# Cross-attention stage with x prepared one batch further ahead, two buffers for x and for the value matrix, and fewer key transfers

### What is the reference?

```python
# x (16, 512, 512), ctx (16, 77, 512), 16 heads of 32, all fp32; W1 (512, 2048), W2 (2048, 512)
q = layernorm(x) @ Wq.T + bq;  k = ctx @ Wk.T + bk;  v = ctx @ Wv.T + bv
attn = softmax(q_heads @ k_heads.T / sqrt(32))          # per batch and head: 512 x 77
x = x + tanh(g0) * ((attn @ v_heads) @ Wo.T + bo)
h = layernorm(x) @ W1 + b1
h = h + (cos(p) * w_real + sin(p) * w_imag) * w_imag * sin(p + 0.1 * h) * 0.1
x = x + tanh(g1) * (relu(h) @ W2 + b2)
```

### Which lines change?

x gets a second buffer (x_odd beside x_in), v_diag too. x of batch b+3 is loaded in slot 2 of batch b, its statistics are taken in slot 3, it is normalised in slot 0 and turned in slot 2 of batch b+1, moved in slot 3 of b+1 and split in slots 0 and 1 of b+2, and its first queries are made in slot 3 of b+2. The keys of two groups come in one transfer per head row (8 key transfers a batch, 16 before); the values of a head lie side by side for both pairs in the scratch tensor. On TensorE chunks 0 and 1 of the transposed probabilities are made at the end of each odd slot, chunk 2 in the next even slot, 3 and 4 ahead of the next odd slot's scores. VectorE copies all five chunks, as before. The low part of the second group of heads is made in the next slot between the two minima. The last four output tiles go to pair_bank.

```diff
-    k_parts = nc.dram_tensor("k_scratch", [B, G, P, 2, M], F32).ap()
+    k_parts = nc.dram_tensor("k_scratch", [B, P, G, 2, M], F32).ap()
...
+        def turn_rows(dve, b, tiles):
+            for tile in tiles:
+                dve.wait_ge(normed, NT * b + tile + 1)
+                dve.transpose(x_rows[b % 2][:, tile, :], x_rows[b % 2][:, tile, :]).then_inc(blocks_turned, 1)
...
-        v_diag = sb(att, "v_diag", [P, 2, G // 2, NC, P])
+        v_diag = [sb(att, f"v_diag{i}", [P, 2, NC, HG, 2 * DH]) for i in range(2)]
+        x_odd = sb(att, "x_odd", [P, NT, D])
+        x_rows = [x_in, x_odd]
...
-        def load_keys(queue, b, g, loaded):
+        def load_keys(queue, b, pair, loaded):
             for j in range(HG):
                 rows = slice(j * DH, (j + 1) * DH)
-                queue.dma_start(k_diag[rows, g, :, j * M:(j + 1) * M].bitcast(F32), k_parts[b, g, rows])\
+                queue.dma_start(k_diag[rows, 2 * pair:2 * pair + 2, :, j * M:(j + 1) * M].rearrange("p g s m -> p (g s) m")
+                                .bitcast(F32),
+                                k_parts[b, rows, 2 * pair:2 * pair + 2].rearrange("p g s m -> p (g s) m"))\
                   .then_inc(loaded, 16)
-        def load_values(queue, b, second, loaded):
-            for j, c, p0, m0, n in pieces[second]:
-                queue.dma_start(v_diag[p0:p0 + n, second, :, c, j * DH:(j + 1) * DH],
-                                by_head(v_rows_all[bass.ds(M * b + m0, n)])[:, :, HG * second + j, :]).then_inc(loaded, 16)
+        def load_values(queue, b, loaded):
+            for second in range(2):
+                for j, c, p0, m0, n in pieces[second]:
+                    h = HG * second + j
+                    queue.dma_start(v_diag[b % 2][p0:p0 + n, second, c, j, :],
+                                    v_rows_all[bass.ds(M * b + m0, n), 2 * DH * h:2 * DH * (h + 1)]).then_inc(loaded, 16)
...
-                    sp.wait_ge(t_full, X_AT + KT)
-                    sp.dma_start(x_in[:, :, :], x_tiles[1]).then_inc(x_loaded, 16)
+                    sp.dma_start(x_odd[:, :, :], x_tiles[1]).then_inc(x_loaded, 16)
...
+                    sums(dve, 2, x_odd)
+                    values_sum(ROUNDS - 1, 0)
+                    statistics(dve, 2)
+                    values_sum(ROUNDS - 1, 1)
+                    normalise(dve, 2, x_odd)
+                    values_sum(ROUNDS - 1, 2)
...
+                    turn_rows(dve, 1, range(NT))
...
+                for b in range(B + 1):
+                    for g in range(G if b < B else 2):
+                        s = Slot()
+                        s.b, s.g, s.odd, s.score = b, g, g % 2 == 1, b < B
+                        s.pair = 2 * b + g // 2 - 1 if 2 * b + g // 2 >= 1 else None
+                        s.next_pair = s.pair + 1 if s.pair is not None and s.odd and s.pair + 1 < 2 * B else None
+                        if s.pair is None and s.odd:
+                            s.next_pair = 0
+                        s.queries = s.output = s.values = None
+                        if s.score and not (b == B - 1 and g == G - 1):
+                            s.queries = (*m.next(), h.next()[0])
+                        if g >= 2 and b >= 1:
+                            s.output = (b - 1, g - 2, *m.next())
+                        if g < 2 and b >= 2:
+                            s.output = (b - 2, g + 2, *m.next())
+                        if s.odd and s.pair is not None:
+                            s.values = [(*m.next(), h.next()[0]) for _ in range(2)]
...
+                    s.earlier_values = slots[i - 1].values if i else None
+                    s.queries_done = slots[i - 1].queries[0] if i and slots[i - 1].queries else None
...
-                def load_x(source):
-                    sp.dma_start(x_in[:, :, :], source).then_inc(x_loaded, 16)
-                def move_blocks(b, parity):
-                    sp.wait_ge(scores_full, 2 * G * (b - 1) + 2)
+                def load_x(b):
+                    for moved in blocks_moved:
+                        sp.wait_ge(moved, 16 * QUADS * (b - 2))
+                    sp.dma_start(x_rows[b % 2][:, :, :], x_tiles[b] if b < B else x1_tiles[b - B]).then_inc(x_loaded, 16)
...
-                        if g == 1 and place != AFTER:
-                            move_blocks(b + 1, 1 - parity)
-                        if g == 2 and place != AFTER:
-                            for moved in blocks_moved:
-                                sp.wait_ge(moved, 16 * QUADS * (b + 1))
-                            if b + 2 >= B:
-                                load_x(x1_tiles[b + 2 - B])
-                            else:
-                                load_x(x_tiles[b + 2])
-                        if g == 3 and place != FIRST:
-                            reload_residual(b, 0)
-                        if g < 3 and place not in (FIRST, SECOND):
-                            reload_residual(b - 1, g + 1)
-                        if place not in (LAST, AFTER):
-                            sp.wait_ge(scores_full, 2 * G * b + 2 * g + 2)
-                            load_keys(sp, b + 1, g, keys_loaded[g])
-                        if s.output:
-                            store_y(s.output[0], s.output[1], s.output[2])
-                        if s.values and place != AFTER and g == 1:
-                            sp.wait_ge(m_full, s.values[1][0])
-                            for second in range(2):
-                                load_values(sp, b, second, values_loaded[second])
...
+                for s in slots:
+                    b, g = s.b, s.g
+                    if g == 2:
+                        if b + 3 <= B:
+                            load_x(b + 3)
+                        if b == B - 1:
+                            for moved in blocks_moved:
+                                sp.wait_ge(moved, 16 * QUADS * B)
+                            sp.dma_start(x_in[:, :, :], x1_tiles[1]).then_inc(x_loaded, 16)
+                        if b + 1 < B:
+                            if b >= 1:
+                                sp.wait_ge(m_full, values_of[2 * b - 1][1][0])
+                            load_values(sp, b + 1, values_loaded[(b + 1) % 2])
+                    if g == 3 and b + 2 <= B:
+                        sp.wait_ge(scores_full, 2 * G * b + 2 * g + 1)
+                        move_blocks(b + 2)
+                    if g == 3 and b >= 1:
+                        reload_residual(b, 0)
+                    if g < 3 and b >= 2:
+                        reload_residual(b - 1, g + 1)
+                    if s.odd and b + 1 < B:
+                        sp.wait_ge(scores_full, 2 * G * b + 2 * g + 2)
+                        load_keys(sp, b + 1, g // 2, keys_loaded[g // 2])
+                    if s.output:
+                        store_y(*s.output[:3])
...
+                def transpose_probs(pair, c):
+                    n, bank = transposed(pair, c)
                     if c in (0, NC - 1):
-                        pe.wait_ge(probs_ready, 2 * G * b + 2 * (g + (c == NC - 1)) + 2)
-                    if not (isinstance(n, int) and n <= 2):
-                        pe.wait_ge(t_copied, n - 2)
+                        pe.wait_ge(probs_ready, 4 * pair + (4 if c else 2))
+                    if c >= 2:
+                        pe.wait_ge(t_copied, NC * pair + c - 1)
+                    elif pair:
+                        pe.wait_ge(late_copied, 2 * (pair - 1) + c + 1)
...
+                    pe.wait_ge(m_split, values[0][0] - 2)
                     for step in range(len(strips[0])):
+                        if step == 1:
+                            pe.wait_ge(m_split, values[1][0] - 2)
...
+                for s in slots:
+                    b, g = s.b, s.g
+                    if not s.score:
+                        block_output(*s.output)
+                        for c in LATE_C if s.odd else (NC - 1,):
+                            transpose_probs(s.pair, c)
+                    else:
+                        if s.odd and s.pair is not None:
+                            for c in LATE_C:
+                                transpose_probs(s.pair, c)
+                        for half in range(2):
+                            scores(b, g, half, s.queries_done)
+                        if s.queries:
+                            queries(b + (g == 3), (g + 1) % G, *s.queries[:2])
+                        if not s.odd and s.pair is not None:
+                            transpose_probs(s.pair, NC - 1)
                         if s.output:
-                            if g == 2:
-                                pe.wait_ge(m_split, last_heads)
-                            block_output(parity ^ (g >= 2), s.output[1], *s.output[2:])
-                        if s.queries and s.output_first:
-                            pe.wait_ge(x_split, NT * (b + 1))
-                            queries(1 - parity, 0, *s.queries[:2])
```

(177 more changed lines are left out.)

261 lines of the change are left out of this document (84 added, 177 removed).

### What does the profiler show before the change?

How to read it: one execution, slowest core, us unless ns; L and a number is a source line. 1 busy time by engine, 2 the same in 40 slices (tenths; PEclk the granted TensorE clock), 3 DMA queues, 4 the chain that set the end, 5 groups by cost and what they waited for, 6 DMA issues and landing times.

```text
span 2291.9 us, 29183 instructions
## 1 busy us (share of the span) xinstructions
PE 2143.9 (94%) x10321; PEld 1718.9 (75%) x10321; DVE 1457.4 (64%) x2521; ACT 1130.3 (49%) x3399; POOL 408.8 (18%) x331
## 2 busy tenths in 40 slices
PE   8877888887888889999999999999999999999999
PEld 7765566665666666788888888888888888888887
DVE  4566666675666665866666666665665665665654
ACT  3365455555555553644444444444444444444443
POOL 3032333332333333010010110110110110110110
PEclk9999899998999999999999999999999999999999
DMA  7434334434334443431231231231232221221210
GB/s 210 149 58 107 93 89 97 101 85 112 98 88 96 98 107 126 125 74 56 55 74 55 56 74 56 51 76 58 39 80 64 39 74 57 54 72 48 65 37 19
DMA packets 383938, 181.89 MB, mean 79 GB/s; under 512 B 305760, under 2 KB 320522, under 8 KB 383793
## 3 DMA queue, kind: packets, MB, share of 16 engines
q1 hardware_dynamic: 382433, 179.52, 31.2%
q0 software_dynamic: 928, 0.48, 0.1%
q10 hardware_dynamic: 432, 0.04, 0.0%
HBM read 106.34 MB, written 56.85 MB: 71 GB/s over the span
## 4 chain that ended last, share of the span: by engine, by line
PE 59%; DVE 1%; ACT 0%; issue 0%; ACTq 0%; DVEq 0%
PE pair_bank L56 30%; PE m_bank L56 30%; DVE w_split L1404 0%; DVE hidden L1438 0%; DVE turns L1434 0%; DVE sine L1431 0%; ACT relu L1364 0%; ACT hidden L1373 0%; ACT turns L1375 0%; DVE stats L180 0%; DVE relu L1421 0%; DVE x_in L205 0%; ACT sine L1380 0%; DVE residual L1446 0%; DVE mean L190 0%
## 5 line engine op out<-in xcount | busy, mean ns | idle before, releaser
L56 PE MATMUL pair_bank<-w_split,relu 128*128 128x512 f32 x3072 | 738.3, 389 | 3.9 <-DVE relu L1421 3.2
L56 PE MATMUL m_bank<-xT,w_split 128*128 128x512 f32 x3024 | 726.4, 389 | 0.0
L56 PEld LDWEIGHTS pair_bank<-w_split,relu 128*128 128x128 f32 x3072 | 576.5, 188 | 125.2 <-issue 3.6
L56 PEld LDWEIGHTS m_bank<-xT,w_split 128*128 128x128 f32 x3024 | 567.6, 188 | 117.7
L1032 ACT ACTIVATE exps<-pair_bank,lowest 128x77 f32<-128x77 f32 x1024 | 317.1, 350 | 205.8 <-DVE lowest L1075 205.8
L1380 ACT ACTIVATE sine<-turns 128x512 f32<-128x512 f32 x256 | 161.8, 632 | 393.6 <-DVE turns L1434 393.6
L1364 ACT ACTIVATE relu<-hidden 128x512 fp32r<-128x512 f32 x256 | 161.9, 632 | 330.8 <-PE m_bank L56 231.7
L1421 DVE SCALAR_TENSOR_TENSOR relu<-hidden,relu 128x512 fp32r<-128x512 f32 x256 | 181.2, 708 | 202.1 <-ACT relu L1364 202.1
L1438 DVE SCALAR_TENSOR_TENSOR hidden<-sine,sine_gain,hidden 128x512 f32<-128x512 f32 x256 | 196.9, 769 | 169.8 <-ACT sine L1380 169.8
L200 POOL TENSOR_TENSOR rstd<-var_eps,minus_half 128x4 f32<-128x4 f32 x32 | 38.2, 1194 | 1152.8 <-DVE var_eps L196 1152.8
L1032 ACT ACTIVATION_READ_ACCUMULATOR exps<-pair_bank,lowest 128x1 f32 x1024 | 237.5, 232 | 0.0
(11 more groups left out here) (120 smaller groups left out, 1819.4 us busy)
## 6 DMA issues: line engine op xcount, KB each, us to landing
x_in<-in_x_dram SPq DMA_DIRECT2D x16, 1024.0 KB, 5.5
residual<-in_x_dram SPq DMA_DIRECT2D x64, 256.0 KB, 2.9
xT<-x_in SPq DMA_DIRECT2D x256, 64.0 KB, 2.3
x_scratch<-residual SPq DMA_DIRECT2D x64, 256.0 KB, 2.3
x_in<-x_scratch SPq DMA_DIRECT2D x16, 1024.0 KB, 5.5
residual<-x_scratch SPq DMA_DIRECT2D x64, 256.0 KB, 3.6
out_dram<-residual SPq DMA_DIRECT2D x64, 256.0 KB, 2.1
quad_scratch<-x_in SPq DMA_DIRECT2D x60, 256.0 KB, 5.1
```

Source lines behind the costliest of these rows:

```text
L56: mm = pe.matmul(out, stationary(s), moving(m), start=first and n == 0, stop=last and n == len(PASSES) - 1)
```

### How fast was the old version?

| | |
|---|---|
| median of three runs | 2297.01 us |
| profiled execution | 2293.67 us |
| its span | 2291.9 us |
| TensorE (PE) busy, whole span | 2143.9 us (94%) |
| 119 to 900 us (attention), PE busy | 654.47 of 781 us, granted clock 0.93 |
| 1020 to 2292 us (feed-forward), PE busy | 1267.98 of 1272 us, granted clock 1.00 |
| VectorE (DVE) / ScalarE (ACT) busy, 119 to 900 us | 510.63 us / 429.08 us |

### What was expected?

TensorE was taken to bound attention: 48.0 us a batch less 7.2 us wait and 1.7 us slow products, plus 2.5 us new waits, gives 41.6 us; 102 us saved over 16 batches, so 2195 us, range 2160 to 2230 us.

### What happened to the run time?

Run time went down by 6.3%.

The kernel after takes 2151.8 us (median of four runs, 2150.01 to 2153.06), against 2296.65 us before in the same session; the ratio is 0.9367, with a 95% interval of 0.935 to 0.9383. That is 144.9 us less. The two profiled executions took 2293.67 and 2152.37 us, so the traces have 141.3 us of difference to account for.

What follows compares the result with a forecast made beforehand.

Steps and rivals of the forecast that it cites:

- TensorE sets the pace: In attention, a batch takes 48.0 us and TensorE is busy for 40.9 us of it, VectorE for only 31.7 us.
- the slow products behind it: After the long wait in attention, 24 value products take 4.46 us against 2.78 us in the other pair; 1.7 us saved.
- Its floor: Attention batch of 39.1 us: 48.0 us less the 7.2 us wait and 1.7 us of slow value products.
- the other pair's wait of 0.94 us: Wait ahead of the other pair's value products, put at 0.9 us a batch; it may stay or go.
- 2.5 us of new waits a batch: In attention, VectorE, busy for 31.7 of 39.1 us, 81%, gives TensorE new waits, making a batch 41.6 us.
- the case without new waits: If no new wait comes up in attention, the gain is 16 times 8.9, 142 us, and the time 2155 us.
- the low end of the range: The fastest whole-kernel time in the predicted range, 2160 us.
- the 7.2 us wait: Last slot's value products wait 7.2 us for the queries' low part, behind VectorE's wait for x; the change removes it.
- VectorE keeps its order of work: In attention, VectorE's order of work stays and it would be busy for 31.7 of 39.1 us.
- halving the key transfers eases the issuing queue: In attention, halved key transfers ease the queue that issues all of them; no size was given.
- setup and the feed-forward part move by a few us: Outside attention, setup and the unchanged 1272 us feed-forward part move by a few microseconds at most.
- the kernel could come out at 2310 us: In attention, steps of x or late copies block TensorE in two slots a batch, over 4.5 us each; slower: 0.04.

### Why the kernel got 145 us faster, and where the forecast went wrong

The main cause: in attention TensorE is the engine that sets the time, and before the change it stood still for 7.66 us in each batch of 48.84 us (means of thirteen batches) at the value products, and the products behind the longest wait ran at a lower clock, 2.03 us a batch. The change closes every one of those waits; a batch takes 39.15 us with TensorE busy throughout at a granted clock of 1.00. Attention shrank by 137.9 us, from 782.3 to 644.4 us. Three parts of the change made this, each shown by a run:

- The load of x. With one buffer, VectorE stood up to 5.5 us in front of the statistics of x, and the low part of the queries, for which the value products wait, stood behind them in VectorE's list. The kernel before with a second buffer and an earlier load of x, and nothing else, took 2226.7 us, 67.9 us less. The kernel after with only its load of x made late took 2225.3 us, 73.5 us more. The Trainium skill, "Trainium Architecture — The Big Picture", section "Inside one NeuronCore", says that each engine has its own instruction stream and that they meet only through semaphores; the traces agree, for here a VectorE wait of 4.61 us for data that the value products don't need was passed on to them, in one batch, as waits of 2.72 and 0.62 us.
- The place of the split of x. The four subtractions stood in front of the minima of slot 3. With the second buffer and the split left out the kernel took 2195.6 us, another 31.1 us less. In the traces the value products waited 13.3 us less (2.31 us became 1.66 us in each steady batch), and TensorE was busy for 18.7 us less, as the slow clock went. Leaving the split out takes away its work as well as its place; that the place matters by itself shows the run that moves only this. Put back late in the kernel after, the split cost 69.9 us, as there the queries wait for it directly. That it can be made two slots earlier is what the longer way of x buys.
- The end of the slot. Before, the value products followed at once on the product whose low part or gating they wait for, and waited for both banks ahead of their first step; that cost 1.66 us in one slot and 0.94 us in another. In the kernel after two chunks of transposes (1.04 us) stand between, and the wait for the second bank comes at the second step. With the end of the slot alone as before, both of these and the output tile ahead of the queries, the kernel after took 2194.0 us, 42.2 us more. With only the output tile ahead of the queries it took 2152.1 us, no more than the kernel after; the other two were not separated.

Taken one after the other the steps are 67.9, 31.1 and 43.8 us (2294.6 to 2226.7 to 2195.6 to 2151.8 us); the last one, measured from the other side, is the 42.2 us. Put back one at a time they cost more, 73.5, 69.9 and 42.2 us, 185.6 us together, so they are not independent: each of the first two brings the slow clock back by itself (TensorE busy for 27.9 and 22.4 us more), while the third does not (0.3 us less). The second buffer of the value matrix was not tried alone, but the kernel before with the second buffer for x and without the split and the kernel after with the old end of the slot, which differ in it too, took 2195.6 and 2194.0 us.

The forecast step by step:

- That TensorE sets the pace, that its idle time is the wait of the value products, and that the gain is the sum of that wait and of the slow products behind it: right. Its floor, 48.0 - 7.2 - 1.7 = 39.1 us a batch, is close to the measured 39.15 us, but in part by luck. The 48.0 us were a window just short of one batch, 7.2 us was the longest of sixteen waits, and the other pair's wait of 0.94 us was not taken off though it went as well. By means over thirteen batches the sum is 48.84 - 6.72 - 0.94 - 2.03 = 39.15 us.
- That VectorE, busy for 81% of that time, would give TensorE about 2.5 us of new waits a batch: wrong, and this is the term that missed. None were measured in the steady batches, though VectorE is busy for 32.08 of their 39.15 us, 82%; over 130 to 850 us the value products wait 2.5 + 0.9 us in all. 2.5 us over 16 batches is 40 us, and 2195 - 40 = 2155 us was named in the forecast as the case without new waits. The 2.5 us came from VectorE's share of busy time alone; no row showed such a wait. Here that share did not decide: what counted was where in VectorE's list stood what TensorE waits for, as the late split shows, which makes TensorE wait 43.6 us with the same work. For the same reason the low end of the range, 2160 us, was too high.
- That taking the load out of its place removes the 7.2 us wait: wrong in its reason. The wait was put down to one chain, but three things stood behind each other. With the load wait alone gone, 2.31 us of it stayed, and in 9 of 13 batches the products behind it stayed slow. The forecast did not name the place of the split, it left the 0.94 us wait as one that may stay or go, and it said that VectorE keeps its order of work, where the diff moves the split and the statistics to other places.
- That halving the key transfers eases the issuing queue: of no effect. With 16 key transfers a batch again the kernel took 2150.9 us.
- That setup and the feed-forward part move by a few us: right, attention starts 4.2 us earlier and the feed-forward part changes by 1 us. Why it starts earlier was not tried.
- That the kernel could come out at 2310 us if two new steps of over 4.5 us a batch stood in front of TensorE: no such wait came. Twice 4.5 us over 16 batches would be 144 us, about the gain, so the sum gives 2299 us and not 2310 us.

### What carries over to other kernels?

A wait is named after what came last; behind it other things may be nearly as late. Before pricing the removal of one, ask when the next would have released the waiter: here a wait of 7.2 us shrank to 2.3, then to 1.7 us, and only the new end of the slot, with other work of TensorE in between and a later wait for the second bank, took it to nothing. In an engine's list, work that nobody waits for yet (statistics, splits of the next batch) belongs behind what the bound engine waits for, and preparing data one batch further ahead is what makes that room.

### What did the runs show of the hardware?

- The clock after short waits. In the kernel before with a second buffer for x, after TensorE's wait of 2.31 us the 24 value products took 4.48 us at a mean granted clock of 0.62, a mixture of the levels 1.2 and 2.4 GHz; with the split left out too, after a wait of 1.66 us in the same place, they took 2.78 us at 1.00. During the 2.3 us itself the granted clock was still 1.00. It is not so each time: of the thirteen waits of 2.30 or 2.31 us with the second buffer alone nine were followed by slow products and four by products at 1.00, as here:

```profile
266.09 2.78 PE L966 MATMUL m_bank<-probsT,v_diag 128*32 128x512 f32 x24 [2.31 <-DVE qT L1093]
```

  With the split put back late, twelve of fourteen waits of 3.1 us were followed by slow queries; in the kernel before, all fourteen waits of 5.7 to 7.2 us were followed by slow products (4.1 to 5.35 us). So the length of a wait alone does not tell whether the clock falls. Windows of the products and of the wait ahead of them, first with the second buffer alone, then with the split left out too:

```profile
571.99:576.47 4.48, 4.48 (x25) 1.20 (x26) 3.80 (x11) 2.11 (x11) 3.65 (x4) 0.62 0.36 98
569.70:571.99 2.29, 0.00 (x1) 0.03 (x2) 1.84 (x5) 2.29 (x14) 0.00 (x0) 1.00 0.61 141
```

```profile
556.61:559.30 2.69, 2.69 (x24) 0.78 (x24) 2.62 (x7) 2.13 (x11) 2.47 (x2) 1.00 0.38 123
554.95:556.61 1.66, 0.01 (x1) 0.03 (x1) 0.90 (x2) 1.61 (x8) 0.00 (x0) 1.00 0.64 171
```

  So with the split left out the wait was 0.65 us shorter, and 1.7 us of slow products went with it. The two kernels differ in VectorE's work too, so the length of the wait is not shown to be the only cause. The Trainium skill, "TensorE: Matmul & The Clock Gate", section "What's actually happening", has TensorE at 1.2 GHz when it has been idle and at 2.4 GHz when busy; the two levels agree with these rows, and one batch with the second buffer alone had 5 us of its 24 products at a granted clock of 0.50.
- The same subtraction had two durations. The four subtractions of the split, each with two inputs from on-chip memory, took 672 to 686 ns each where GpSimd stood idle (slot 1 of the kernel after), and 635 to 1746 ns, median 1192 ns, where GpSimd multiplies probabilities and adds the bias (the kernel after with the split put back late). GpSimd's own bias addition took 1.70 us there and 1.29 us elsewhere.

```profile
L1071 DVE TENSOR_TENSOR xT<-xT,xT x63: 672/679/686, 129.7 to 700.5; 128x512 fp32r<-128x512 f32 x63
```

```profile
L1071 DVE TENSOR_TENSOR xT<-xT,xT x56: 635/1192/1746, 166.2 to 740.9; 128x512 fp32r<-128x512 f32 x56
```

  The Trainium skill, "SBUF — State Buffer", section "SBUF: two separate sides", says that a VectorE operation with two inputs in this memory and a GpSimd operation that reads it take turns at a shared port pair; the overlap of both engines' lines in the timeline, and both being longer, agree. So the earlier place of the split is also the cheaper one.
